# Layer 1 of a two-layer graph network: edge sums by one-hots of 128-edge tiles into an SBUF table, in place of scans along the partitions

**Profile.** The page is one execution under the profiler, slowest core; times in us unless marked ns, Lnnn a source line. Parts: engine busy times, 40 slices in busy tenths (PEclk is TensorE's granted clock), DMA queues, the critical chain, the costliest instruction groups (busy, mean ns, idle before and its releaser), DMA issues. The chain is left out here.

```text
span 4519.5 us, 41544 instructions
## 1 busy us (share of the span) xinstructions
PE 911.9 (20%) x3091; PEld 603.6 (13%) x3091; DVE 2282.5 (51%) x9502; ACT 785.8 (17%) x1441; POOL 3299.7 (73%) x3493
## 2 busy tenths in 40 slices
PE   7301111112112000000193221122222221112027
PEld 7201101001001000000051110011111111001026
DVE  2107656656666666566573344344334344334448
ACT  2001101001001000000052222222222222222125
POOL 6677777777777777777576777777777777777755
PEclk6555556556555555555595555555555555555569
DMA  9803333423323322223285666666666666666769
GB/s 351 315 25 125 103 116 97 133 87 107 124 86 107 98 81 89 81 81 118 89 272 180 238 209 214 210 237 240 241 240 212 230 226 210 213 218 233 256 215 326
DMA packets 347475, 794.55 MB, mean 176 GB/s; under 512 B 94902, under 2 KB 235419, under 8 KB 317796
## 3 DMA queue, kind: packets, MB, share of 16 engines
q1 hardware_dynamic: 164706, 380.87, 23.9%
q0 software_dynamic: 137712, 276.64, 20.2%
q10 hardware_dynamic: 44818, 135.00, 7.7%
HBM read 420.40 MB, written 371.83 MB: 175 GB/s over the span
## 5 line engine op out<-in xcount | busy, mean ns | idle before, releaser
L577 POOL DMA_INDIRECT sb_big<-x,sb_idx x1549 | 1464.3, 945 | 502.0 <-issue 471.7
L577 POOL DMA_INDIRECT sb_big<-zu_rows,sb_idx x1531 | 1444.8, 944 | 482.2 <-issue 466.7
L1468 DVE SCALAR_TENSOR_TENSOR ps_V<-ps_V,sb_keepc,sb_big 128x256 f32<-128x256 f32 x1518 | 748.1, 493 | 152.2 <-DMA sb_big<-x,sb_idx 61.1
L1055 ACT COPY sb_big<-ps_V 128x1024 f32<-128x1024 f32 (+1 forms) x414 | 399.4, 966 | 1296.1 <-DVE ps_V L1468 1293.0
L764 PE MATMUL ps_T<-sb_ident,sb_xg 128*128 128x128 f32 x392 | 114.6, 390 | 2400.4 <-ACT sb_tileT L900 1645.5
L1468 DVE SCALAR_TENSOR_TENSOR ps_V<-ps_E,sb_keepc,sb_big 128x256 f32<-128x256 f32 x46 | 22.7, 493 | 999.7 <-DMA sb_big<-x,sb_idx 960.3
L1231 DVE TENSOR_TENSOR sb_big<-ps_V,sb_big 128x2176 f32<-128x2176 f32 x46 | 111.5, 2424 | 588.5 <-DMA sb_big<-zu_rows,sb_idx 588.5
L764 PEld LDWEIGHTS ps_T<-sb_ident,sb_xg 128*128 128x128 f32 x392 | 71.8, 200 | 2458.8 <-ACT sb_tileT L900 1657.3
L1274 DVE TENSOR_TENSOR_SCAN sb_big<-ps_E,sb_big 128x34 f32<-128x34 f32 x2944 | 355.4, 213 | 1.6
L1222 DVE TENSOR_TENSOR_SCAN ps_V<-ps_V,sb_big 128x34 f32<-128x34 f32 x2944 | 354.7, 224 | 0.0
L577 POOL DMA_INDIRECT sb_hn<-rows,sb_nidx x196 | 189.4, 967 | 64.9 <-issue 56.4
(11 more groups left out here) (240 smaller groups left out, 1718.7 us busy)
## 6 DMA issues: line engine op xcount, KB each, us to landing
rows<-sb_big SPq DMA_DIRECT2D x46, 3072.0 KB, 10.4
rows<-sb_big SPq DMA_DIRECT2D x46, 1280.0 KB, 10.6
rows<-sb_big ACTq DMA_DIRECT2D x46, 1224.0 KB
z_at_start<-sb_big ACTq DMA_DIRECT2D x46, 1088.0 KB, 9.6
sb_big<-z_at_start SPq DMA_DIRECT2D x46, 1088.0 KB, 5.0
sb_zx<-zu_rows SPq DMA_DIRECT2D x2816, 0.2 KB
sb_big<-x SPq DMA_DIRECT2D x1920, 1.0 KB
sb_xg<-in_x_dram SPq DMA_DIRECT2D x36, 768.0 KB, 6.4
```

The lines of the kernel that those rows point to most:

```text
L577: pool.indirect_dma_start(to, None, table, bass.IndirectOffsetOnAxis(ap=index.bitcast(U32), axis=0), **more).then_inc(done, 16)
L1055: act.copy(slot1[s][:, cols, :], V0[:, first_word:first_word + width].rearrange("p (c f) -> p c f", f=D)).then_inc(col_copied, 1)
L1468: dve.scalar_tensor_tensor(out=sums_at(j), in0=before, scalar=keepc[:, j:j + 1], in1=slot1[s][:, j, :], op0=ALU.mult, op1=ALU.add).then_in ...
```

**Timings so far.**

| what | value |
|---|---|
| median of three runs | 4526.63 us (4522.52 to 4536.12) |
| the profiled execution's own time, and its span | 4521.27 us, 4519.5 us |
| busy: GpSimd (POOL) | 3299.7 us, 73% |
| busy: VectorE (DVE) | 2282.5 us, 51% |
| busy: TensorE matmuls (PE), weight loads (PEld) | 911.9 us, 603.6 us |
| busy: ScalarE (ACT) | 785.8 us, 17% |
| granted TensorE clock, mean of the span | 0.551 |
| HBM read, written | 420.40 MB, 371.83 MB |

**Computes.**

```python
# x: (12500, 256); src, dst: (200000,), sorted by dst
x = layernorm(x + layer0(x, U, Dmat, head_w, edge_index))
summed = segment_sum(x[src], dst, 12500)
counts = segment_sum(ones, dst, 12500)
agg = summed / maximum(counts, 1.0)[:, None]
h = relu(agg @ W_l.T + b_l + x @ W_r.T) + x
out = layernorm(x + h)
```

**Change tried.** Layer 1 no longer sums along the partitions. Every 128 edges in order make a tile, one edge to a partition. Each edge has the rank of its destination among the nodes that have edges; within a tile the local ranks start at 0 and stay under 128. VectorE makes one-hots of the local ranks for four tiles at a time, TensorE multiplies a tile's rows by its one-hot (two matmuls of 128 columns, for the two halves of the features), and VectorE adds the product from PSUM into a window of a table of sums in SBUF, turned (features by ranks), that begins at the tile's first rank, read into registers. The stores of running sums, the repair and the node gathers go. GpSimd gathers into two slots of 13 tiles; of each 52 tiles SyncE fetches one row by row and ScalarE another, into rows of their own. In the closing stage GpSimd copies a block's window out of the table and makes a one-hot of the places; TensorE multiplies by W_l first and then spreads the ranks to the nodes. The tables (ranks, turned source indices, places) are made once, before the edges of layer 0.

```diff
...
+    LOOK = 2 * C
     RB = 16
+    TQ = 13
+    QE = TQ * P
+    QS = 8
+    IT = QS * TQ
+    NI = E // (IT * P)
+    NQE = E // QE
+    ETAIL = E - NQE * QE
+    NT = -(-E // P)
+    TT = NT - NI * IT
+    BT = 4
+    NBT = IT // BT
+    KH = 7
+    HALF = IT // 2
+    SP_AT, ACT_AT = 46, 50
...
-    rows1 = nc.dram_tensor("rows1", (EP, D), F32, kind="Internal").ap()
+    rank_rows = nc.dram_tensor("rank_rows", (P * TQ,), I32, kind="Internal").ap()
+    place_rows = nc.dram_tensor("place_rows", (NP,), BF16, kind="Internal").ap()
...
+        acc = big[:, 0:KD * RANKS].rearrange("p (k r) -> p k r", k=KD)
...
+        slot = [words(a, TQ * D).rearrange("p (c f) -> p c f", f=D) for a in (GB * D, HN + GB * D)]
...
+        tile_sums = [[V0[:, (b * BT + j) * D:(b * BT + j + 1) * D].rearrange("p (k r) -> p k r", k=KD)
+                      for j in range(BT)] for b in range(2)]
...
-            def store_rows1(i, s):
-                c = S1 * i + s
-                sp.wait_ge(col_copied, c * NGC + CA // GC)
-                sp.dma_start(edge_cols(rows1, c)[:, 0:CA, :], slot1[s][:, 0:CA, :]).then_inc(r_stored[s], 16)
-                sp.wait_ge(col_copied, (c + 1) * NGC)
-                sp.dma_start(edge_cols(rows1, c)[:, CA:C, :], slot1[s][:, CA:C, :]).then_inc(r_stored[s], 16)
...
+                fetch_rows(1, sp_rows[k], x1, D, row1_fetched[k])
+            def tiles_round(i, store=True, load=True, last=False):
+                if store:
+                    bg_store(1, i - 1)
+                if load:
+                    bg_load(1, i)
+                fetch_row1(i, 1)
+                if not last:
+                    stage_rows(1, 2 * i + 2)
+                    fetch_row1(i + 1, 0)
+                    stage_rows(1, 2 * i + 3)
...
-            def gather_rows1(i, s):
-                pool.wait_ge(idx1_ready[s], i + 1)
-                wait(pool, r_stored[s], 32 * i)
+            def gather_tiles(i, q, n=TQ):
+                pool.wait_ge(idx1_ready, QS * i + q + 1)
+                first = isinstance(i, int) and i == 0
+                if q >= 2:
+                    pool.wait_ge(batch_made, NBT * i + (TQ * (q - 1) - 1) // BT + 1)
+                elif not first:
+                    pool.wait_ge(batch_made, NBT * (i - 1) + (IT + TQ * (q - 1) - 1) // BT + 1)
                 pool.sem_inc(gate, 1)
-                for j in range(C - 1 if s == 1 else C):
-                    gather(slot1[s][:, j, :], x1, idx[s][:, j:j + 1], r_gathered[int(j >= CA)][s])
-            rounds(pool, NCH // S1, lambda i: [gather_rows1(i, s) for s in range(S1)])
-            for s in range(NCH % S1):
-                gather_rows1(NCH // S1, s)
-            for s in range(S1):
-                pool.wait_ge(r_stored[s], 32 * (NCH // S1 + (s < NCH % S1)))
-            pool.wait_ge(mend_dve, DA + 1)
-            gather(got[:, :], rows1, end_i[:, 0:1], mend_dma, EP - 1)
-            pool.wait_ge(mend_dve, DA + 10)
-            pool.indirect_dma_start(rows1, bass.IndirectOffsetOnAxis(ap=end_i[:, 0:1].bitcast(U32), axis=0),
-                                    got[:, :], None, bounds_check=EP - 1, oob_is_err=False
-                                    ).then_inc(mend_dma, 16)
-            pool.wait_ge(mend_dma, 64)
-            node_gathers(1)
+                for k in range(n):
+                    at = (TQ * q + k) % HALF
+                    if at == SP_AT or (at == ACT_AT and not (first and q < QS // 2)):
+                        continue
+                    gather(slot[q % 2][:, k, :], x1, idx1[:, q, k:k + 1], r_gathered[int(k >= KH)][q % 2])
+            rounds(pool, NI, lambda i: [gather_tiles(i, q) for q in range(QS)])
+            gather_tiles(NI, 0, TT)
...
+            pool.wait_ge(acc_step, NT)
+            for g in range(NG):
+                at_rank = [pool.alloc_register(f"rank{g}_{k}") for k in range(GB + 1)]
+                pool.load(at_rank, rank_of_i[0:1, g, :])
+                at_rank = [pool.snap(r, donate=True, min_val=0, max_val=N) for r in at_rank]
+                for q in range(NQ):
+                    wait(pool, n_turned[1], NQ * (g - 1) + q + 1)
+                    for j, b in enumerate(PAIRS[q]):
+                        pool.tensor_copy(windows[q][:, j, :, :], acc[:, :, bass.ds(at_rank[b], P)]).then_inc(windows_made, 1)
+                pool.wait_ge(places_loaded[g % 2], 16 * (g // 2 + 1))
+                wait(pool, n_made[1], NQ * (g - 1))
+                pool.tensor_scalar(spread[g % 2][:, :, :], places[g % 2][:, :, :], node[:, 0:1], None, ALU.is_equal
+                                   ).then_inc(spread_made, 1)
...
+            def sum_tiles(i, m, n=BT):
+                wait(pe, hot1_made, NBT * i + m + 1)
+                wait(pe, acc_step, BT * (NBT * i + m - 1))
+                pe.sem_inc(gate, 1)
+                first = isinstance(i, int) and i == 0
+                for j in range(n):
+                    u = BT * m + j
+                    q, k = u // TQ, u % TQ
+                    if k in (0, KH):
+                        pe.wait_ge(r_gathered[int(k >= KH)][q % 2], landed(i, q, int(k >= KH)) if n == BT else
+                                   16 * (KH * QS // 2 * NI + TT))
+                    rows = slot[q % 2][:, k, :]
+                    if u % HALF == SP_AT:
+                        pe.wait_ge(row1_fetched[u // HALF], 16 * P * (i + 1))
+                        rows = sp_rows[u // HALF]
+                    elif u % HALF == ACT_AT and not (first and u < HALF):
+                        pe.wait_ge(act1_fetched[u // HALF], 16 * P * (i + (u > HALF)))
+                        rows = act_rows[u // HALF]
+                    for h in range(KD):
+                        mm = pe.matmul(tile_sums[m % 2][j][:, h, :], rows[:, h * P:(h + 1) * P], tile_hot[m % 2][:, j, :],
+                                       start=True, stop=True)
+                mm.then_inc(batch_made, 1)
...
+                for m in range(NBT):
+                    if with_background and m % 3 == 0 and m // 3 <= GB:
+                        background_step(1, i, m // 3)
+                    sum_tiles(i, m)
...
+            for g in range(NG):
+                for q in range(NQ):
+                    wait(pe, n_copied[1], NQ * (g - 1) + q + 1)
+                    pe.wait_ge(windows_made, GB * g + PAIRS[q][-1] + 1)
+                    for j, b in enumerate(PAIRS[q]):
+                        for k in range(KD):
+                            mm = pe.matmul(T_of[q][:, j, :], windows[q][:, j, k, :], WT[:, 0, k, :],
+                                           start=(k == 0), stop=(k == KD - 1))
+                    mm.then_inc(n_turned[1], 1)
+                pe.wait_ge(spread_made, g + 1)
+                for q in range(NQ):
+                    wait(pe, n_taken[1], NQ * (g - 1) + q + 1)
+                    pe.wait_ge(n_copied[1], NQ * g + q + 1)
+                    for j, b in enumerate(PAIRS[q]):
+                        mm = pe.matmul(O_of[q][:, j, :], spread[g % 2][:, b, :], turned1[q][:, j, :],
+                                       start=True, stop=True)
+                    mm.then_inc(n_made[1], 1)
...
+            def tiles_round(i, with_background=True, last=False):
+                for b in range(GB + 1):
+                    if with_background:
+                        background_step(1, i, b)
+                    part = 2 * P // (GB + 1)
+                    if b * part < P:
+                        fetch_rows1(i, 1, b * part, part)
+                    elif not last:
+                        fetch_rows1(i + 1, 0, b * part - P, part)
+                    if b == GB // 2 and not last:
+                        stage_rows1(2 * i + 2)
+                    if b == GB and not last:
+                        stage_rows1(2 * i + 3)
...
+            dve.wait_ge(tiles_loaded, 16 * 7)
+            done(dve.tensor_tensor(starts, dst_q[:, 1:QE + 1], dst_q[:, 0:QE], ALU.not_equal))
+            done(dve.tensor_tensor_scan(ranks, starts, starts, 0.0, ALU.add, ALU.max))
+            dve.sem_inc(tiles_dve, 1)
+            tile_ranks = ranks.rearrange("p (k e) -> p k e", e=P)
+            dve.tensor_tensor(starts.rearrange("p (k e) -> p k e", e=P), tile_ranks,
+                              tile_ranks[:, :, 0:1].broadcast_to([P, TQ, P]), ALU.subtract).then_inc(tiles_dve, 1)
+            dve.wait_ge(tiles_pe, 2)
+            done(dve.tensor_scalar(first_rank[:, :], tile_ranks[:, :, 0], Q[1][:, 2 * P + TQ - 1:2 * P + TQ], -1.0,
+                                   ALU.add, ALU.add))
+            dve.tensor_copy(first_rank_i[:, :], first_rank[:, :]).then_inc(tiles_dve, 1)
+            dve.tensor_copy(ranks, src_q[:, :])
+            turned_tiles = V0[:, 0:LT].rearrange("p (k q) -> p k q", q=P)
+            dve.wait_ge(tiles_pe, 3)
+            dve.tensor_copy(localT.rearrange("p (q k) -> p k q", k=TQ), turned_tiles).then_inc(tiles_dve, 1)
+            dve.wait_ge(tiles_pe, 4)
```

(223 more changed lines are left out.)

547 lines of the change are left out of this document (270 added, 277 removed).

**Outcome.** Change in run time: -0.47%.

The kernel with the change takes 4503.22 us (median of 12 runs, 4498.25 to 4518.25) against 4523.55 us (median of 12, the three from before among them): a ratio of 0.9953, interval 0.9942 to 0.9963. The forecast of 4444 us (4400 to 4505) had the direction and counted on four times the gain: 83 us, and 20 us came. The time lies just inside the range, 2 us under its upper end. The profiled execution took 4500.77 us, its span is 4498.9 us.

The account below looks back on a forecast made before the run. The prediction took layer 1's row gathers, one after another on GpSimd at 1.25 us each, as the pace. It summed 56 + 21 - 4 + 10 = 83 us less, giving 4444 us, range 4400 to 4505 us.

Parts of the forecast that it names:

- 45 x 1.25 = 56 us less: Layer 1's row gathers on GpSimd: 1,504 issued in place of 1,549, at 1.25 us each, saves 56 us.
- That the two queues can keep up, with 106 us of fetches in a round of 125: SyncE and ScalarE row fetches in layer 1: 256 rows want 106 us of a 100-gather round, 125 us.
- A short stall at each handover of a slot: GpSimd in layer 1: a milder slowdown, a short stall per 13-tile slot handover, covered by the range's upper end.
- TensorE as the strongest way to a slower kernel: Layer 1 matmuls at clock 0.50: 1.30 us a tile, 1.63 with background, ending near 5,100 us; slower overall 0.09.
- The add: VectorE in layer 1: about the old sum's 493 ns plus a quarter of a one-hot, well below 1.25 us.
- The repair, 21 us: Between layer 1's sums and the closing stage: repair of sums across partitions disappears, saving 21 us.
- The 4 us given back for draining: End of layer 1's sums: draining the last tiles costs 4 us, taken off the gain.
- The closing stage, 10 us: Closing stage, 158 us before: VectorE work stays, 98 gathers give way to GpSimd copies, saving 10 us.
- The preparation, charged at nothing since VectorE is idle there: Preparation of the tiles: falls into a stretch where VectorE is idle, so nothing is charged.
- The stores of the sums, which set nothing: Layer 1: the removed stores of sums ran beside the gathers and set nothing, so no gain from them.

**Why the forecast was too good.**

**Main cause: the gathers that were saved did not shorten the stage, because the row fetches that saved them made GpSimd wait as long.** GpSimd issues 45 gathers fewer, 56 us by the kernel before, and from its first gather of layer 1 to its last it took 1937 us against 1936. It loses 49 us waiting for TensorE to free a slot, beyond its usual gaps, and 8 us once behind the clearing of the table. With the background's load ahead of the row fetches in every round, and TensorE waiting for 4 gathers of a slot first and not for 7, those waits fell from 59 to 16.5 us and the kernel from 4503.2 to 4463.6 us; by the traces the stretch of gathers then took 1893 us, 43 us less than before the change. With no rows fetched by the queues the waits vanish too, and the 59 gathers that come back bring it to 4528.7 us. The 20 us that the change did gain come from elsewhere, by the two traces: 19.8 us from the repair and the node gathers' wait for it, 8.8 us from the closing stage, less 6.9 us before layer 1 and 1.1 us in the sums.

**The step that failed was "45 x 1.25 = 56 us less".** It counted 45 gathers fewer at GpSimd's issue rate and took that rate for the pace of the stage; the stretch of gathers came out 1.4 us longer, not 56 us shorter. The rate was right (945 ns and 0.30 us, 1,504 gathers). What it left out is the wait for a free slot. By the code, two slots of 13 tiles took the place of three chunks of 34 columns, so a short halt of TensorE now reaches GpSimd; no run changed the number or the size of the slots.

- *That the two queues can keep up, with 106 us of fetches in a round of 125.* True for the rows: a fetch of 128 takes 51 us. But SyncE's queue also carries the background's loads, in program order. The load for the second round stood behind a 51-us fetch that nobody needed yet; TensorE waited 39.4 us, GpSimd 27.5. Moving that one load moved the wait to the next round (28.8 us, no gain); moving all of them removed it (4486.6 us).
- *A short stall at each handover of a slot, held by the upper end of the range.* It is there, though not at each: 1.2 to 2.8 us once in most rounds of the changed kernel, some 22 us in all beyond the gaps. The slot of 11 gathers is not enough for it; it comes where the background's load is in flight as well. With the load moved ahead in every round, the seventh gather of the slot took 6.3 to 6.9 us to reach TensorE beside store and load, and GpSimd waited; in the one round that had the store alone it took 3.3 us, and GpSimd did not. That 4503 us lies in the range at all is luck: the range allowed for the small stall, and the long wait had no place in it.
- *TensorE as the strongest way to a slower kernel.* The forecast feared 1.30 us a tile, 0.86 of matmuls and 0.44 of exposed loads at a granted clock of 0.50. It did not come, for both reasons that the forecast hoped for: the granted clock rose to 0.80, where the matmuls came to 1026.0 / 1563 = 0.66 us a tile, and the loads ran beside them. Even in a stretch at 0.50 with gathered tiles at hand (3071.33 to 3075.00, 17 matmul records, four to a tile) a tile took about 0.86 us. In the kernel with fewer waits the same work fitted in 43 us less.
- *The add.* 424 ns against 493 for the old sum, and a one-hot for four tiles 687: 0.6 us a tile, off the path as forecast.
- *The repair, 21 us.* 19.8 measured. The 4 us given back for draining were not needed: a drain of 8 us lay already in the old stage (last gather to last sum), and there is one of 8 us now.
- *The closing stage, 10 us.* 8.8 measured.
- *The preparation, charged at nothing since VectorE is idle there.* The first gather of layer 1 starts 6.9 us later. In the seven traces with the same preparation it starts 4 to 20 us later than in the one before, and 3 to 9 us of that are there when the scatter ahead of layer 0's edges ends (337.1 us before, 340.1 to 346.4 after). With one trace of the kernel before, how much of this the preparation costs is not known; which instruction costs it was not tried.
- *The stores of the sums, which set nothing.* They went, HBM written fell from 371.83 to 166.73 MB, and a gather kept its 945 ns and its gap of 0.30 us.

What stays open: that the background's load delays the gathers beside it is read from rounds with and without it; no run took it away in all rounds, and a store alone still went with a wait of 0.8 us in one round of the changed kernel. The 7.9 us behind the clearing of the table was read from the trace and not tried. The intervals of the single edits overlap that of the changed kernel; what orders them is the waits and the length of the stretch of gathers in one trace each (1937 us with the change, 1926 with 4 gathers first, 1923 with the load moved in every round), and only the kernel with both edits in all rounds is clear of the changed one by time.

**What to carry to other kernels.**

When a stream of gathers is the pace, a gather saved is worth its issue time only as long as nothing else stops the stream: look at what must happen before its buffer comes free, and shrink that chain before the count. Work that is moved onto a queue delays everything that the queue already carried; put the transfer that an in-order engine meets next ahead of the one needed half a round later, in every round, since curing one round only moves the wait to the next.

**What the runs showed of the hardware.**

How long a 128 KB gather takes from its start on GpSimd (0.95 us of it GpSimd's own record) until TensorE goes on with it depended on what else moved. Where SyncE and ScalarE fetched no rows, it was 2.7 to 2.9 us in most slots (the seventh gather of a slot, rounds in mid-stage). Beside their row fetches it was 2.9 to 3.9 us in the fourth slot of a round and 4.7 to 6.4 us in the eighth, both in the changed kernel; with a background store and load issued just ahead it was 6.3 to 6.9 us. This is what makes seven gathers too many to wait for in a slot of 11. The Trainium skill, "DMA: Bandwidth & Descriptors", section "Anatomy of one DMA — SWDGE (gpsimd) path", fits a fixed 2.0 us and the bytes at 436 GB/s, an estimate of 2.3 us for 128 KB. The shortest times here lie 0.4 to 0.6 us above that, and the late ones at more than twice; the measurement decides.

A row fetched by itself cost 0.40 us of SyncE's queue with 1 KB (51.01 us for 128) and 0.41 us with 256 bytes (36.29 us for 88, in the kernel before).

TensorE's granted clock was 0.50 through the old stage, with matmuls in 19% of it, and 0.80 through the new one, with 64%.
